# Loading x behind the fourth tile of adj instead of at the head of the queue

## The diff under test

The loads of `xr` (x) and `later` (the constants for x and the item tail) are issued ahead of the load that brings tiles 4 and 5. The item tail's product and its bias addition move to piece 5. The transposes of x go through `aux` at pieces 7, 8 and 9, each copied by ScalarE after the splits of the same piece; the statistics are taken behind the low split of piece 7, the deviation behind that of piece 8, and the normalisation, its transposes and the user product follow two to six pieces later than before. VectorE's first weight bias, which stood between two statistics, now comes first.

```diff
--- before.py
+++ after.py
@@ -88,11 +88,14 @@
 TAIL_HIGH = (14, 16)
 TAIL_LOW = (16, 20)
 TAIL_PRODUCT = 24
-STATS_FIRST = 6
-DEVIATION = 0
-NORMAL = (5, 6, 7)
-NORMAL_ROUNDS = (8, 10, 12)
-USER_PRODUCT = 18
+X_LOAD = 4
+TAIL_ITEMS = 5
+X_ROUNDS = (7, 8, 9)
+STATS = 7
+DEVIATION = 8
+NORMAL = (11, 12, 13)
+NORMAL_ROUNDS = (13, 15, 17)
+USER_PRODUCT = 20
 WARM = 7
 
 
@@ -287,9 +290,10 @@
                 sp.dma_start(a_ring[:, at:at + cols], source).then_inc(a_in[load % A_UNITS], 16)
 
             sp.dma_start(first[:, :], first_cols).then_inc(first_in, 16)
-            sp.dma_start(xr[:, :], x_rows).then_inc(x_in, 16)
-            sp.dma_start(later[:, :], later_cols).then_inc(later_in, 16)
             for load, pieces in enumerate(LOADS):
+                if X_LOAD in pieces:
+                    sp.dma_start(later[:, :], later_cols).then_inc(later_in, 16)
+                    sp.dma_start(xr[:, :], x_rows).then_inc(x_in, 16)
                 for g in range(1, GROUPS):
                     if LOAD_BEFORE[g] in pieces:
                         load_items(g)
@@ -320,11 +324,6 @@
 
             act.wait_ge(eps_set, 1)
             nc.scalar.activation(std[:, 0:1], eps[:, :], ACT.Sqrt)
-            for r in range(ROUNDS):
-                cols = round_cols(r)
-                act.wait_ge(x_t_done, r + 1)
-                nc.scalar.activation(xo[:, cols], sums[r][:, 0:cols.stop - cols.start],
-                                     ACT.Copy).then_inc(x_t_copied, 1)
             high_h(0)
             for i in range(N_PIECES):
                 high_piece(i)
@@ -352,6 +351,10 @@
                     nc.scalar.activation(tail_weights[:, :], tail_sum[:, :], ACT.Copy).then_inc(tail_weights_high, 1)
                 for r in range(ROUNDS):
                     cols = round_cols(r)
+                    if X_ROUNDS[r] == i:
+                        act.wait_ge(x_t_done, r + 1)
+                        nc.scalar.activation(xo[:, cols], aux[:, 0:cols.stop - cols.start],
+                                             ACT.Copy).then_inc(x_t_copied, 1)
                     if NORMAL_ROUNDS[r] == i:
                         act.wait_ge(normal_t_done, r + 1)
                         nc.scalar.activation(user_t[:, cols], aux[:, 0:cols.stop - cols.start],
@@ -405,22 +408,23 @@
 
             nc.vector.memset(tail_moving[:, 0:WIDTHS[0]].bitcast(F32), 1.0).then_inc(warm_ready, 1)
             nc.vector.memset(tail_moving[:, WIDTHS[0]:].bitcast(F32), 1.0).then_inc(constants_set, 1)
-            dve.wait_ge(x_in, 16)
-            for g in range(XG):
-                if g == STATS_FIRST:
-                    add_bias(0)
-                last = nc.vector.bn_stats(stats[:, g, :], xr[:, g * HID:(g + 1) * HID])
-            last.then_inc(stats_done, 1)
-            dve.wait_ge(later_in, 16)
-            dve.wait_ge(tail_multiplied, 1)
-            nc.vector.tensor_tensor(tail_sum[:, :], aux[:, 0:HID], b_tail, ALU.add).then_inc(tail_summed, 1)
+            add_bias(0)
             low_h(0)
-            dve.wait_ge(stats_done, 1)
-            for g in range(XG):
-                last = nc.vector.bn_aggr(mean_var[:, g, :], stats[:, g, :])
-            last.then_inc(moments_done, 1)
             for i in range(N_PIECES):
                 low_piece(i)
+                if i == TAIL_ITEMS:
+                    dve.wait_ge(later_in, 16)
+                    dve.wait_ge(tail_multiplied, 1)
+                    nc.vector.tensor_tensor(tail_sum[:, :], aux[:, 0:HID], b_tail, ALU.add).then_inc(tail_summed, 1)
+                if i == STATS:
+                    dve.wait_ge(x_in, 16)
+                    for g in range(XG):
+                        last = nc.vector.bn_stats(stats[:, g, :], xr[:, g * HID:(g + 1) * HID])
+                    last.then_inc(stats_done, 1)
+                    dve.wait_ge(stats_done, 1)
+                    for g in range(XG):
+                        last = nc.vector.bn_aggr(mean_var[:, g, :], stats[:, g, :])
+                    last.then_inc(moments_done, 1)
                 if i == DEVIATION:
                     dve.wait_ge(std_done, 1)
                     nc.vector.reciprocal(rstd[:, :], std[:, :]).then_inc(rstd_done, 1)
@@ -514,21 +518,26 @@
             pe.wait_ge(warm_ready, 1)
             warm_up(WARM)
             multiply_items(0)
-            pe.wait_ge(x_in, 16)
-            pe.wait_ge(later_in, 16)
-            for r in range(ROUNDS):
-                transpose_users(sums[r], r).then_inc(x_t_done, 1)
-            nc.tensor.matmul(aux[:, 0:HID], item_tail_t, w_item, start=True, stop=True).then_inc(tail_multiplied, 1)
-            pe.wait_ge(x_t_copied, ROUNDS)
             for i in range(N_PIECES):
                 for g in range(1, GROUPS):
                     if H_BEFORE[g] == i:
                         multiply_items(g)
+                if i == TAIL_ITEMS:
+                    pe.wait_ge(later_in, 16)
+                    nc.tensor.matmul(aux[:, 0:HID], item_tail_t, w_item, start=True,
+                                     stop=True).then_inc(tail_multiplied, 1)
                 for r in range(ROUNDS):
+                    if X_ROUNDS[r] == i:
+                        pe.wait_ge(x_in, 16)
+                        if r == 0:
+                            pe.wait_ge(tail_summed, 1)
+                        else:
+                            pe.wait_ge(x_t_copied, r)
+                        transpose_users(aux, r).then_inc(x_t_done, 1)
                     if NORMAL_ROUNDS[r] == i:
                         pe.wait_ge(normal_done, r + 1)
                         if r == 0:
-                            pe.wait_ge(tail_summed, 1)
+                            pe.wait_ge(x_t_copied, ROUNDS)
                         else:
                             pe.wait_ge(user_done, r)
                         transpose_users(aux, r).then_inc(normal_t_done, 1)
```

## The computation

```python
h = jnp.maximum(_layernorm(x, axis=-1), 0.0)
x = x + _L0_gnn_ref(h, item_feat, adj, W_item, b_item, W_user, b_user)

def _L0_gnn_ref(user_feat, item_feat, adj, W_item, b_item, W_user, b_user):
    h = item_feat @ W_item.T + b_item
    b = user_feat @ W_user.T + b_user
    return jax.nn.relu(adj @ h + b)
```

## Baseline

| what | value |
|---|---|
| time, median of 3 runs | 183.81 us (183.58 to 185.33) |
| the profiled execution, its time | 184.99 us |
| the profiled execution, span of the slowest core | 182.9 us (cores 181.7 to 182.9) |
| TensorE (PE) busy | 168.4 us, 92% |
| VectorE (DVE) busy | 140.1 us, 77% |
| ScalarE (ACT) busy | 115.3 us, 63% |
| HBM read | 56.16 MB |
| the main DMA queue's share of the 16 engines | 93.5% |

### Its profile

The page is one execution under the profiler, slowest core; times in us unless marked ns, Lnnn a source line. Parts: engine busy times, 40 slices in busy tenths (PEclk is TensorE's granted clock), DMA queues, the critical chain, the costliest instruction groups (busy, mean ns, idle before and its releaser), DMA issues.

```text
span 182.9 us, 2399 instructions; the slowest of 8 cores (181.7 to 182.9 us)
## 1 busy us (share of the span) xinstructions
PE 168.4 (92%) x896; PEld 157.6 (86%) x896; DVE 140.1 (77%) x136; ACT 115.3 (63%) x115; POOL 0.2 (0%) x4
## 2 busy tenths in 40 slices
PE   6649399999999999999999999999989999999992
PEld 4648399997888799999999998998979999989791
DVE  2385199677799969969796797876968969968791
ACT  3081479866997966656565566755757648757640
POOL 0000000000000000000000000000000000000000
PEclk9996969999999999999999999999999999999999
DMA  6899999999999999999999999999999999999612
GB/s 195 208 324 316 330 322 343 321 349 343 330 335 335 351 334 337 335 356 315 346 326 328 334 348 344 330 326 340 343 339 324 341 313 351 316 342 321 218 51 93
DMA packets 9835, 56.95 MB, mean 311 GB/s; under 512 B 1104, under 2 KB 1616, under 8 KB 6112
## 3 DMA queue, kind: packets, MB, share of 16 engines
q1 hardware_dynamic: 9824, 56.81, 93.5%
HBM read 56.16 MB, written 0.64 MB: 310 GB/s over the span
## 4 chain that ended last, share of the span: by engine, by line
DMA 43%; PE 35%; DVE 7%; issue 6%; ACT 6%; SPq 2%; ACTq 0%; DVEq 0%
DMA a_ring<-adj_blocks 43%; PE sums L475 31%; DVE low_ring L391 5%; ACT high_ring L317 5%; PE h_ps L468 3%; DVE tail_moving L445 1%; PE aux L505 1%; DVE h_sum L376 1%; SPq L287 1%; SPq L278 0%; ACT h_high L310 0%; DVE h_low L383 0%; DVE xo L400 0%; ACT tail_moving L342 0%; SPq L291 0%
## 5 line engine op out<-in xcount | busy, mean ns | idle before, releaser
L391 DVE TENSOR_TENSOR low_ring<-a_ring,high_ring 128x1250 fp32r<-128x1250 f32 (+3 forms) x79 | 111.1, 1439 | 27.9 <-ACT high_ring L317 27.4
L317 ACT ACTIVATE high_ring<-a_ring 128x1250 fp32r<-128x1250 f32 (+3 forms) x79 | 94.4, 1231 | 46.5 <-DMA a_ring<-adj_blocks 45.6
L475 PE MATMUL sums<-high_ring,h_high 128*128 128x416 f32 (+1 forms) x234 | 59.8, 363 | 6.7 <-ACT high_ring L317 6.5
L475 PE MATMUL sums<-low_ring,h_high 128*128 128x416 f32 (+1 forms) x234 | 59.7, 364 | 0.8 <-DVE low_ring L391 0.6
L475 PE MATMUL sums<-high_ring,h_low 128*128 128x416 f32 (+1 forms) x234 | 57.7, 354 | 0.0
L475 PEld LDWEIGHTS sums<-high_ring,h_high 128*128 128x128 f32 x234 | 42.7, 191 | 9.8 <-issue 9.2
L475 PEld LDWEIGHTS sums<-low_ring,h_high 128*128 128x128 f32 x234 | 43.7, 192 | 5.9 <-DVE low_ring L391 5.3
L475 PEld LDWEIGHTS sums<-high_ring,h_low 128*128 128x128 f32 x234 | 44.5, 190 | 0.5
L468 PEld LDWEIGHTS h_ps<-first,item_ring 128*128 128x128 f32 x144 | 19.1, 202 | 0.1
L468 PE MATMUL h_ps<-first,item_ring 128*128 128x128 f32 x144 | 19.0, 284 | 0.0
L376 DVE TENSOR_TENSOR h_sum<-h_ps,first 128x768 f32<-128x768 f32 x13 | 12.4, 952 | 3.7 <-PE h_ps L468 3.7
(11 more groups left out here) (29 smaller groups left out, 21.8 us busy)
## 6 DMA issues: line engine op xcount, KB each, us to landing
a_ring<-adj_blocks SPq DMA_DIRECT2D x29, 1250.0 KB, 19.8
a_ring<-adj_blocks SPq DMA_DIRECT2D x14, 625.0 KB, 20.7
item_ring<-item_groups SPq DMA_DIRECT2D x12, 384.0 KB, 20.7
a_ring<-adj_blocks SPq DMA_DIRECT2D x3, 624.0 KB, 20.5
a_ring<-adj_blocks SPq DMA_DIRECT2D x2, 627.0 KB, 20.5
xr<-x_rows SPq DMA_DIRECT2D x1, 640.0 KB, 6.3
first<-first_cols SPq DMA_DIRECT2D x1, 512.0 KB, 3.8
a_ring<-adj_blocks SPq DMA_DIRECT2D x1, 416.0 KB, 18.6
```

The costliest lines, as they stand in the source:

```text
L317: nc.scalar.activation(ring(high_ring, HIGH_UNITS, i), raw(i), ACT.Copy).then_inc(high_done, 1)
L391: nc.vector.tensor_tensor(ring(low_ring, LOW_UNITS, i), raw(i), ring(high_ring, HIGH_UNITS, i).bitcast(F32), ALU.subtract).then_inc(low_do ...
L475: return nc.tensor.matmul(sums[b][:, 0:WIDTHS[b]], weights[:, at:at + HID], moving[:, lo:hi], start=start, stop=stop)
```

## On the chip

Change in run time: +0.62%.

The changed kernel takes 184.98 us (median of 7 executions, 184.34 to 185.76) against 183.74 us (7 executions): a ratio of 1.0062, 95% interval 1.0034 to 1.0091. The loss is small, and the interval lies clear of 1. A few executions, in which a core or a whole die ran longer by some per cent, are left out of every median and ratio in this document. The profiled execution took 185.7 us, its slowest core (core 3) a span of 183.7 us. The one of before took 184.99 us, 1.25 us above its median, so the two spans show less than the whole difference.

A forecast was written before the change was run, and what follows sets the result against it. DMA was taken to bound the kernel. Minus 3 us for four tiles, given back at the fifth, plus about 2 us of compute, absorbed, made net about -0.3 us: 183.5 us forecast, range 181.9 to 185.2.

The forecast's parts named there:

- the band called the likeliest: Whole kernel: measured time within 1% of the time before, given a chance of 0.63.
- What bounds the kernel: From 40 to 100 us DMA feeds the kernel: queue share 1.00 of the 16 engines at 336 GB/s.
- the room: From 40 to 100 us, VectorE and ScalarE have 10 and 18 us free of 60; PE's 59.10 leave little.
- The first four tiles 3 us earlier, given back at the fifth: Queue head: tiles 0 to 3 land about 0.92 MB earlier, minus 3 us; tile 4 and all behind unchanged.
- the net gain of 0.3 us: Whole kernel: net about -0.3 us, for a queue that meets large transfers sooner.
- About 2 us of compute, absorbed while splits wait for DMA: x work moved into the fuller stretch adds about 2 us of compute, hidden while ScalarE's splits wait for DMA.
- The strongest way named for slower: Statistics and transposes (2.1 + 1.3 us) delay splits as TensorE catches up; backlog reaches the end, about 187 us; over 1% slower: 0.15.

## Review

### Why the prediction was wrong

The measured time of 184.98 us lies in the range of 181.9 to 185.2, and the change of 0.62% in the band called the likeliest. The direction was wrong: 0.3 us faster was forecast, and it is 1.2 us slower.

**What bounds the kernel: half right.** DMA was said to feed the kernel, at a share of 1.00 and 336 GB/s, and its rate after the change is the same (338 GB/s). But DMA was the slower of two nearly equal chains. TensorE's own work from the tail product (the last 16 items, added ahead of piece 24; a piece is one tile of adj, but for the last six tiles) to the end takes 102.6 us, and the profiled execution before took about 106.9 us for it: 4.3 us of reserve, or by estimate about 3 us in an ordinary execution, as this one was 1.25 us longer than the median. The prediction took 10 us of VectorE's idle time and 18 us of ScalarE's from 40 to 100 us for the room, when the room that counted was TensorE's; its 59.10 busy us of 60 were noted and passed over.

**The first four tiles 3 us earlier, given back at the fifth: right, in size by luck.** Tiles 0 to 3 landed 2.9 to 3.3 us earlier, and tiles 4 and 5 within 0.2 us of when they had (medians of the cores). But the sum as written, 0.92 MB at 0.195 to 0.231 MB per us, gives 4.0 to 4.7 us and not 3. TensorE was still 1.8 us ahead at piece 4. It brought no time, since the end was set elsewhere: no run shows the net gain of 0.3 us, which was put down to large transfers sooner in the queue and had no row behind it. With x put back at the head of the queue and all else as changed, the kernel took 185.49 us (1.0103 of before), so the late load did not cause the loss.

**"About 2 us of compute, absorbed while splits wait for DMA": the step that failed.** From piece 4 to piece 24 TensorE lost 6.2 us against the kernel before, three times that. The work moved into the stretch is at most 1.7 us of TensorE (1.3 of transposes, 0.4 of the item tail). The rest is waits that no sum of busy times shows. ScalarE runs ahead of TensorE, splitting pieces into their high parts as they land. A copy of a transpose, placed at the piece at which TensorE transposes, stops it until TensorE gets there: 5.7 to 6.4 us a core in the changed kernel (3.0 to 4.4 before), once 1.93 us while TensorE still worked on a group of weights. The lead is then gone, VectorE idles (2.20 us in that case), and TensorE waits for splits.

The Trainium skill states, on its page "TensorE: Matmul & The Clock Gate" (section "Architectural detail: the array is 16× 32×32, not 1× 128×128"), that the queues of ScalarE and VectorE are strictly first in, first out. The trace agrees: no split passed the copy that stood for 1.93 us.

**The main cause, shown by the number that isolates it.** ScalarE's waits for TensorE at the copies out of the spare bank make TensorE late. With those copies alone put one or two pieces behind their transposes, all else as changed, TensorE reached the tail product 3.45 us earlier, of the 4.4 us that the change had lost there, and the median core's span was 180.75 us, as before the change (180.8), against 182.0 us in the changed kernel. From the tail product on, TensorE never waits in the changed kernel, so what its lag exceeds the reserve by goes to the end: that is the 1.2 us by which the kernel is slower. A pair of runs on another chip agrees: with the copies two pieces behind and the x work spaced out, the kernel took 1.0002 (0.9975 to 1.0029) of the time before, with all the work kept and the late loads too. With only those copies put back at their transposes it took 1.0045 (1.0019 to 1.0072), and TensorE was 4.6 us later at piece 44.

**The strongest way named for slower: right in kind.** It was that the x work holds up the splits while TensorE catches up and the backlog is carried to the end, at 187 us. That happened; the price was mis-sized, since the reserve took most of the lag (4.4 us at the tail product, 1.24 us in the time). It was laid to the statistics and transposes; spreading the statistics over four pieces won 0.4 us at the tail product.

**What stays open.** The kernel before had up to three such waits, 3.0 to 4.4 us in all on a core, at pieces 8, 10 and 12, and lost little by them. There only the splits of the weights and a copy of 0.3 us stood close to the copies; in the change, tail copies of 1.25 us and the normalisation do, and with the normalisation moved to pieces 26 to 41, where two of its three parts still stood one piece behind a copy, the loss stayed (1.0064). That a wait costs most where more work stands right behind it fits all of this, and was not isolated. Nor were the shares of spacing and spread statistics in the full recovery. The 3 us of reserve in an ordinary execution are an estimate, since each kernel was profiled in one execution. No run shows a gain in time from the late load.

### What to carry to other kernels

An engine that prepares work for another lives by its lead. Put an instruction that waits for the follower some pieces after the one at which the follower acts, so that the wait is over when it is reached (shown here); do not stack other work behind it (it fits these runs, but was not isolated). Before moving work out of an idle start, find the reserve of the engine that comes second to the bottleneck: compare the time from a late mark to the end with that engine's own work over the same stretch (106.9 and 102.6 us here), in an execution that took about the median time: here the profiled one took 1.25 us more and made the reserve look larger. A lag below the reserve costs nothing here; what exceeds it reaches the end, and each core's early delays with it.

### What was not expected of the hardware

The first ten microseconds are slow whatever is loaded, which the prediction had only supposed: over the cores 141 to 204 GB/s and then 227 to 276 in each five with adj in front, 153 to 195 and 231 to 287 with x in front, against 334 to 340 from 40 to 100 us. In the first five the 16 DMA engines are busy for a share of 0.52 to 0.79 only; in the next five for 0.81 to 1.00, and the rate is still lower than later. And three products of the same widths take 2.10 us on TensorE with plain fp32 operands (the user product) and 0.57 us with fp32r ones (the tail product), as the chain after the change shows; moving the user product moves much more than its size suggests.
